# In-place softmax in a ring of eight units, with a longer lag and a new order on VectorE, in a cross-attention and FFN kernel

### Which function is being tuned?

```python
x = x + heads_out(softmax(mask(q(layernorm(x)) @ k(ctx).T / sqrt(32)))) @ v(ctx)) @ Wo.T + bo   # 16 heads of 32
h = relu(layernorm(x) @ W1 + b1)                                                                # 512 -> 2048
x = x + h @ W2 + b2                                                                             # 2048 -> 512
```

### What was edited?

A unit's scores, exponentials and scaled P now lie in one buffer of a ring of eight; before, they were read into `sc` (four units) and the exponentials went to `pr` (four units). P is transposed three slots behind. In each of its rounds VectorE first copies out what stands in PSUM from the slot before (`late`), then reads scores, then inverts. Both halves of a transposed x tile are made by VectorE; before, ScalarE made the high half. The steps of the projections, the x transposes and the P V products have other slots. The FFN weight steps of GpSimd are spread over the last two blocks, and the loads of the first FFN weights are issued one block earlier. At the start a third K product stands ahead of the first q product, and the splitting of Wq is divided three to one between ScalarE with VectorE, and GpSimd.

```diff
-LAG = 2
+LAG = 3
+DEPTH = 8
 STEPS = {
-    0: [("q", 1, 0, 1)], 1: [("q", 1, 1, 4)], 2: [("q", 2, 0, 2)], 3: [("q", 2, 2, 4), ("o", 0, 0, 1)],
-    4: [("o", 0, 1, 2)], 5: [("o", 0, 2, 4), ("q", 3, 0, 1)], 6: [("q", 3, 1, 2)], 7: [("q", 3, 2, 4)],
-    8: [("o", 1, 0, 1)], 9: [("o", 1, 1, 3)], 10: [("o", 1, 3, 4), ("o", 2, 0, 1)], 11: [("o", 2, 1, 3)],
-    12: [("o", 2, 3, 4)], 13: [("q0", 0, 0, 3)], 14: [("q0", 0, 3, 4), ("o", 3, 0, 1)], 15: [("o", 3, 1, 4)],
+    0: [("q", 1, 0, 1)], 1: [("q", 1, 1, 4)], 2: [("q", 2, 0, 3)], 3: [("q", 2, 3, 4)],
+    4: [("o", 0, 0, 1)], 5: [("o", 0, 1, 4)], 6: [("q", 3, 0, 2)], 7: [("q", 3, 2, 3)],
+    8: [("q", 3, 3, 4)], 9: [("o", 1, 0, 2)], 10: [("o", 1, 2, 4)], 11: [("o", 2, 0, 2)],
+    12: [("o", 2, 2, 4)], 13: [("q0", 0, 0, 3)], 14: [("q0", 0, 3, 4), ("o", 3, 0, 2)], 15: [("o", 3, 2, 4)],
 }
-X_SLOTS = {7: 0, 8: 1, 9: 2, 11: 3}
+X_SLOTS = {6: 0, 8: 1, 9: 2, 10: 3}
-PV_SLOTS = {2: 3, 6: 0, 10: 1, 14: 2}
+PV_SLOTS = {3: 3, 7: 0, 11: 1, 15: 2}
-APPLY_SLOTS = {5: 0, 6: 1, 7: 2, 9: 3}
-BIAS_SLOTS = {1: 0, 3: 1, 6: 2, 9: 3}
+APPLY_SLOTS = {5: 0, 7: 1, 8: 2, 9: 3}
+BIAS_SLOTS = {2: 0, 5: 1, 8: 2, 11: 3}
-W_SLOTS = {u: u - 2 for u in range(2, UNITS)}
+EARLY_W = {6 + n: n for n in range(4 * FREE_CHUNKS)}
+LATE_W = {10 + n: 4 * FREE_CHUNKS + n for n in range(6)}
...
+    def before_last(self):
+        return isinstance(self.i, int) and (self.i, self.b) == (PAIRS - 1, 0)
...
-        sc = sb("sc", [P, TILES, 4, KEYS])
-        pr = sb("pr", [P, TILES, 4, KEYS])
+        sc = sb("sc", [P, DEPTH, 4, KEYS])
...
-                if blk.last:
-                    sp.wait_ge(wq_ready, KC // 2)
-                    sp.wait_ge(wq_split, KC)
+                if blk.before_last():
+                    sp.wait_ge(wq_ready, KC - 1)
+                    sp.wait_ge(wq_split, 2)
...
-                        if blk.last and t == TILES - 1:
+                        if blk.before_last() and t == TILES - 1:
                             for m in range(STAGE, EARLY):
                                 sp.wait_ge(w_step, 4 * (m - STAGE + 1))
                                 load_chunk(m)
...
-            pe.wait_ge(wq_ready, KC // 2)
-            pe.wait_ge(wq_split, KC)
             pe.wait_ge(x_out, TILES)
+            k_product(2)
+            pe.wait_ge(wq_ready, KC - 1)
+            pe.wait_ge(wq_split, 2)
             job_steps(0, JOB_BANK[0], "q0", 0, 0, KC)
...
             def exps(blk, u):
-                j = u % 4
+                n = u % DEPTH
                 act.wait_ge(maxed, blk.at(UNITS, u + 1))
-                wait(act, turned, blk.at(UNITS, u - 3))
                 for t in range(TILES):
-                    last = act.activation(pr[:, j, t, :], sc[:, j, t, :], ACT.Exp, bias=neg_max[:, j, t:t + 1],
-                                          scale=-1.0, accum_out=row_sum[:, j, t:t + 1])
+                    last = act.activation(sc[:, n, t, :], sc[:, n, t, :], ACT.Exp, bias=neg_max[:, n, t:t + 1],
+                                          scale=-1.0, accum_out=row_sum[:, n, t:t + 1])
...
-                    if u in X_SLOTS:
-                        t = X_SLOTS[u]
-                        x_hi(blk.x_no(t), RING_BANK[RING.index(("x", t)) % 2], t, 1 - blk.b)
...
+            def x_both(no, src, t, par):
+                dve.wait_ge(x_done, no + 1)
+                dve.tensor_copy(xT_hi[par][:, :, t * P:(t + 1) * P],
+                                src[:, :].rearrange("p (k j) -> p k j", j=P)).then_inc(x_hi_done, 1)
+                x_lo(no, src, t, par)
...
             def attention(blk):
                 for u in range(UNITS):
                     c, j = divmod(u, 4)
-                    for ahead in COPIES[j]:
-                        copy(blk, 4 * c + ahead)
+                    if not (blk.first and u == 0):
+                        late(*blk.unit(u - 1))
+                    for ahead in READS[j]:
+                        read_scores(blk, 4 * c + ahead)
                     if u in STATS_SLOTS:
                         count(STATS_SLOTS[u], blk.at(16, 32))
                     if not (blk.first and u == 0):
                         invert(*blk.unit(u - 1))
                     if u in STATS_SLOTS:
                         mean(blk.at(TILES, TILES + STATS_SLOTS[u]), STATS_SLOTS[u])
-                    if not (blk.first and u == 0):
-                        late(*blk.unit(u - 1))
                     if u in APPLY_SLOTS:
                         normalise(APPLY_SLOTS[u], blk.at(1, 2))
...
-                    if blk.last and u in W_SLOTS:
-                        if W_SLOTS[u] == 4 * FREE_CHUNKS:
+                    if blk.before_last() and u in EARLY_W:
+                        make_weights(EARLY_W[u], EARLY_W[u] + 1)
+                    if blk.last and u in LATE_W:
+                        if u == min(LATE_W):
                             pool.wait_ge(job_done, blk.job("q", GROUPS - 1) + 1)
-                        make_weights(W_SLOTS[u], W_SLOTS[u] + 1)
+                        make_weights(LATE_W[u], LATE_W[u] + 1)
```

More of the change, by code:

```diff
@@ L64 @@
 STEPS = {
[4 rows of a table removed]
[4 rows of a table added]
 }
-X_SLOTS = {7: 0, 8: 1, 9: 2, 11: 3}
+X_SLOTS = {6: 0, 8: 1, 9: 2, 10: 3}
 JOBS = [(slot, kind, which) for slot in range(UNITS) for kind, which, _, end in STEPS[slot] if end == KC]
-PV_SLOTS = {2: 3, 6: 0, 10: 1, 14: 2}
+PV_SLOTS = {3: 3, 7: 0, 11: 1, 15: 2}
 STATS_SLOTS = {0: 0, 1: 1, 2: 2, 3: 3}
 RSTD_SLOT = 4
-APPLY_SLOTS = {5: 0, 6: 1, 7: 2, 9: 3}
-BIAS_SLOTS = {1: 0, 3: 1, 6: 2, 9: 3}
-COPIES = {0: (0, 1), 1: (2,), 2: (3,), 3: ()}
+APPLY_SLOTS = {5: 0, 7: 1, 8: 2, 9: 3}
+BIAS_SLOTS = {2: 0, 5: 1, 8: 2, 11: 3}
+READS = {0: (0, 1), 1: (2,), 2: (3,), 3: ()}
 KV_SLOTS = {0: "k", 1: "v"}
 WO_SLOTS = {6 + n: n for n in range(2 * KC)}
-W_SLOTS = {u: u - 2 for u in range(2, UNITS)}
 FREE_CHUNKS = 2
+EARLY_W = {6 + n: n for n in range(4 * FREE_CHUNKS)}
+LATE_W = {10 + n: 4 * FREE_CHUNKS + n for n in range(6)}
 EARLY = STAGE + 2
@@ L201, in build @@
         rstd = sb("rstd", [P, TILES])
-        neg_max = sb("neg_max", [P, TILES, 4])
-        row_sum = sb("row_sum", [P, TILES, 4])
-        row_inv = sb("row_inv", [P, TILES, 4])
+        neg_max = sb("neg_max", [P, DEPTH, 4])
+        row_sum = sb("row_sum", [P, DEPTH, 4])
+        row_inv = sb("row_inv", [P, DEPTH, 4])
         xn = sb("xn", [P, TILES, D])
@@ L516, in turn @@
                 for t in range(TILES):
-                    last = pe.transpose(dst[:, t * P:(t + 1) * P], pr[:, u % 4, t, :], ident[:, :])
+                    last = pe.transpose(dst[:, t * P:(t + 1) * P], sc[:, u % DEPTH, t, :], ident[:, :])
                 last.then_inc(turned, 1)
@@ L581, in attention @@
                     if blk.first and KV_SLOTS.get(u) == "k":
-                        k_product(2)
                         k_product(3)
@@ L651, in _ @@
             up(0, 1)
+            turn(end, 2)
             p_v(end, GROUPS - 1, late_by=1)
@@ L710, in _ @@
             act.wait_ge(in_wq, 16)
-            for k in range(KC // 2):
+            for k in range(KC - 1):
                 act.activation(wq_hi[:, k, :], wq_raw[:, k, :], ACT.Copy).then_inc(wq_hi_done, 1)
@@ L809, in _ @@
             k_out(1)
+            k_out(2)
             q_out(0, JOB_BANK[0], 0, 0)
@@ L823, in late @@
                     t = X_SLOTS[u]
-                    x_lo(blk.x_no(t), RING_BANK[RING.index(("x", t)) % 2], t, 1 - blk.b)
+                    x_both(blk.x_no(t), RING_BANK[RING.index(("x", t)) % 2], t, 1 - blk.b)
                 for kind, which, job, n in blk.jobs(u):
@@ L834, in late @@
                 if blk.first and KV_SLOTS.get(u) == "k":
-                    k_out(2)
                     k_out(3)
@@ L841, in invert, with read_scores @@
             def invert(blk, u):
-                t = u % TILES
+                n = u % DEPTH
                 dve.wait_ge(exped, blk.at(UNITS, u + 1))
-                wait(dve, scaled, blk.at(UNITS, u - 3))
-                dve.reciprocal(row_inv[:, t, :], row_sum[:, t, :]).then_inc(inverted, 1)
-            def copy(blk, u):
+                dve.reciprocal(row_inv[:, n, :], row_sum[:, n, :]).then_inc(inverted, 1)
+            def read_scores(blk, u):
                 c, j = divmod(u, 4)
                 dve.wait_ge(scored, blk.at(UNITS, 4 * c + 4))
-                wait(dve, exped, blk.at(UNITS, u - 3))
+                wait(dve, turned, blk.at(UNITS, u + 1 - DEPTH))
                 if u == 0:
@@ L856, in copy @@
                     last = dve.tensor_tensor_reduce(
-                        sc[:, j, t, :], S_BANK[j][:, t * KEYS:(t + 1) * KEYS], mask_bias[:, blk.b, t, :],
-                        -1.0, 3.4e38, ALU.add, ALU.min, neg_max[:, j, t:t + 1])
+                        sc[:, u % DEPTH, t, :], S_BANK[j][:, t * KEYS:(t + 1) * KEYS], mask_bias[:, blk.b, t, :],
+                        -1.0, 3.4e38, ALU.add, ALU.min, neg_max[:, u % DEPTH, t:t + 1])
                 last.then_inc(maxed, 1)
@@ L951, in scale @@
```

(18 more changed lines are left out.)

### What does the profiler show before the change?

The page is one execution under the profiler, slowest core; times in us unless marked ns, Lnnn a source line. Parts: engine busy times, 40 slices in busy tenths (PEclk is TensorE's granted clock), DMA queues, the critical chain, the costliest instruction groups (busy, mean ns, idle before and its releaser), DMA issues.

```text
span 1149.2 us, 18308 instructions
## 1 busy us (share of the span) xinstructions
PE 1082.6 (94%) x5988; PEld 855.1 (74%) x5988; DVE 502.2 (44%) x1800; ACT 409.4 (36%) x1379; POOL 332.7 (29%) x316
## 2 busy tenths in 40 slices
PE   7978989889889879999999999999999999999998
PEld 6556666666666548888888888888888888888887
DVE  3657676676676623434224224224324224323222
ACT  1578787887878740111111111111111111111110
POOL 2356455464554877921001001001001000100100
PEclk8989999999999979999999999999999999999999
DMA  9011221222212337203003003003003003001001
GB/s 320 1 47 38 84 84 54 82 61 83 84 56 84 102 92 217 77 1 110 1 1 110 0 0 110 0 0 110 0 0 110 0 0 108 2 0 49 25 1 37
DMA packets 46192, 67.10 MB, mean 58 GB/s; under 512 B 4272, under 2 KB 17072, under 8 KB 46128
## 3 DMA queue, kind: packets, MB, share of 16 engines
q1 hardware_dynamic: 45696, 66.34, 17.6%
q10 hardware_dynamic: 432, 0.01, 0.0%
HBM read 49.56 MB, written 16.78 MB: 58 GB/s over the span
## 4 chain that ended last, share of the span: by engine, by line
PE 73%; issue 10%; POOL 9%; DVE 4%; DMA 2%; ACT 1%; SPq 0%; POOLq 0%; DVEq 0%
PE bank L457 22%; PE bank L459 22%; PE bank L458 22%; POOL pr L955 6%; DVE sc L856 2%; PE bank L485 2%; PE bank L506 2%; PE bank L517 2%; POOL res L942 1%; PE bank L527 1%; DMA wq_raw<-in_wqT 1%; DMA w_stage<-in_w 1%; POOL mask_bias L948 1%; PE bank L535 1%; POOL rstd L938 0%
## 5 line engine op out<-in xcount | busy, mean ns | idle before, releaser
L736 ACT ACTIVATE h_raw<-bank,b_col 128x512 f32<-128x512 f32 x128 | 88.2, 690 | 592.8 <-PE bank L459 592.8
L886 DVE CAST h_hi<-h_raw 128x512 fp32r<-128x512 f32 x128 | 63.5, 496 | 459.5 <-ACT h_raw L736 459.5
L692 ACT ACTIVATE pr<-sc,neg_max 128x128 f32<-128x128 f32 x512 | 198.4, 391 | 66.8 <-DVE neg_max L856 66.8
L457 PE MATMUL bank<-w_chunk,h_lo 128*128 128x512 f32 x512 | 200.6, 392 | 0.0
L457 PE MATMUL bank<-xT_hi,w_chunk 128*128 128x512 f32 x512 | 200.1, 391 | 0.0
L459 PE MATMUL bank<-xT_hi,w_chunk 128*128 128x512 f32 x512 | 199.8, 390 | 0.0
L458 PE MATMUL bank<-xT_lo,w_chunk 128*128 128x512 f32 x512 | 199.8, 390 | 0.0
L459 PE MATMUL bank<-w_chunk,h_hi 128*128 128x512 f32 x512 | 199.4, 390 | 0.0
L458 PE MATMUL bank<-w_chunk,h_hi 128*128 128x512 f32 x512 | 199.3, 389 | 0.0
L955 POOL TENSOR_TENSOR pr<-pr,row_inv 128x512 f32<-128x512 f32 x128 | 134.6, 1052 | 176.4 <-DVE row_inv L845 176.4
L942 POOL TENSOR_TENSOR res<-res,b_row 128x512 f32<-128x512 f32 x32 | 45.4, 1451 | 411.5 <-DMA res<-x_between 411.5
(11 more groups left out here) (60 smaller groups left out, 1275.9 us busy)
## 6 DMA issues: line engine op xcount, KB each, us to landing
xn<-in_x SPq DMA_DIRECT2D x32, 256.0 KB, 2.6
res<-in_x SPq DMA_DIRECT2D x32, 256.0 KB, 2.7
x_between<-res SPq DMA_DIRECT2D x32, 256.0 KB, 2.5
xn<-x_between SPq DMA_DIRECT2D x32, 256.0 KB, 2.6
w_stage<-in_w SPq DMA_DIRECT2D x32, 256.0 KB, 3.8
res<-x_between SPq DMA_DIRECT2D x32, 256.0 KB, 3.0
out<-res SPq DMA_DIRECT2D x32, 256.0 KB, 2.2
mask_sb<-in_mask SPq DMA_DIRECT2D x8, 256.0 KB, 3.0
```

The source lines that it names most:

```text
L457: pe.matmul(out_ap, a_lo, b_hi, start=start, stop=False)
L692: last = act.activation(pr[:, j, t, :], sc[:, j, t, :], ACT.Exp, bias=neg_max[:, j, t:t + 1], scale=-1.0, accum_out=row_sum[:, j, t:t + 1])
L736: act.activation(h_raw[:, m % 2, :], UP_BANK[m % 2][:, :], ACT.Relu, bias=b1_col[:, m:m + 1]).then_inc(relued, 1)
L886: dve.tensor_copy(h_hi[:, m % 2, :], h_raw[:, m % 2, :]).then_inc(hi_done, 1)
```

### How long did it take before?

| what | value |
|---|---|
| time, median of 3 runs | 1148.54 us (1148.02 to 1149.47) |
| the profiled execution | 1150.99 us, span 1149.2 us |
| TensorE busy | 1082.6 us (94%) |
| VectorE, ScalarE, GpSimd busy | 502.2, 409.4, 332.7 us |
| TensorE busy from 480 to 1149 us (the FFN) | 665.93 of 669 us |
| 240 to 280 us (attention): TensorE, VectorE, ScalarE, GpSimd | 35.20, 27.40, 33.00, 20.84 of 40 us |
| scores of successive groups begin at | 246.64, 258.79, 271.06, 282.77 us |
| all waits of TensorE from 80 to 390 us, by the view of waits | 35.0 us |
| TensorE before the first q product (from 16.31 us) | 4.84 us without a matmul on the chain |
| TensorE clock granted, 410 to 420 us | 0.50 |

### Did it help?

Faster: a run takes 2.7% less time than it did.

The changed kernel takes 1117.1 us as the median of four runs (1115.18 to 1121.91), beside 1148.28 us for the kernel before; the ratio is 0.9734 with a 95% interval of 0.9707 to 0.9762. The forecast was 1120 us.

The account below looks back on a forecast made before the run. TensorE was taken to set the attention pace only in part, with ScalarE nearly as tight. From 1148.5 us, 19 (seven blocks), 6 (end) and 3 (start) come off, giving 1120.5; predicted 1120 us, range 1106 to 1136.

Parts of the forecast that it names:

- Step 1: Attention blocks: TensorE's 9.3 + 9.3 us wait for x's low half comes from VectorE's order; the new order removes it.
- Step 2: Attention blocks: TensorE's 7.8 us wait for GpSimd's scaled P is covered by the third slot of lag.
- Step 3: Attention groups: the loop keeps 1.5 to 2 us ScalarE idle per group; 2.7 of 5.4 us per block come back.
- a wait that was forecast: Attention blocks: P V products will still wait for the last P copy; no size given.
- Step 4: Attention blocks: ScalarE, idle 44.7 us for row maxima, is nearly as tight as TensorE; the change returns 14.1 us of x copies.
- Step 5: End of attention: FFN weight load a block earlier, 6 us; start: K product moved and Wq split, about 3 us.

### Why the forecast time came out right, and which of its reasons did not

The time was right: 1120 us was forecast, with 1106 to 1136 around it, and 1117.1 us was measured (ratio 0.9734, interval 0.9707 to 0.9762). One of its reasons was wrong, two of its terms were too small, and one step had no effect of its own.

**The main cause.** The 31.2 us come from the two ends, which gave 12.5 us when they were changed alone on the kernel before (1135.5 us), and from the attention blocks, which leaves them 18.7 us. In the blocks the largest cause that is shown is the order of VectorE's work. TensorE's transposes and P V products share two PSUM banks, and each waits until VectorE or ScalarE has emptied the bank. VectorE takes its work in order. Before, its round began with the next scores, for which it stood idle 51.3 us between 80 and 360 us, while transposed x lay finished in PSUM behind it and TensorE waited 18.6 us for that bank and that x. The change empties PSUM first. With all else that it changes there, a steady block (the mean of the six in the middle) is shortened from 47.30 to 44.73 us. The new order on VectorE, with GpSimd's mask bias made two slots earlier, is what a run shows of this by itself: put alone into the kernel before, the two gained 9.3 us (1139.4 us) and took a block to 45.85 us. The changed kernel cannot do without the order: with the old one put back into it the time was 1193.6 us, and TensorE waited 44.5 us in 280 for oT's low half alone. These 76 us are not what the order gained, though. In the new slots oT's low half falls in VectorE's rounds that read a new group; in the old slots it did not, and TensorE waited 4.0 us for it in the same stretch. The Trainium skill, on the page "PSUM — Partial Sum Buffer" (Engine vs sequencer instructions), says that the queues of ScalarE, VectorE and GpSimd are strict first in, first out. The trace agrees: with oT's low half placed behind the score reads, VectorE waited 2.43 us for scores although ScalarE's oT copy was done at 247.55 us, and began the low half only at 250.53 us.

**Step 1: the wait for x's low half is one of order, not of work.** Right for the kernel before, and the q product's wait is gone. In the changed kernel the new slots do it as well: with VectorE's old order put back there no x wait was listed, as the x copies now fall in rounds that read no new group. The new x slots were not tried alone on the kernel before. And the order is not enough. Put alone into the kernel before, it took the x waits from 18.6 to 3.6 us and still gained only 3.6 us (1145.9 us), because VectorE then stood 2.4 us a block at the mask bias, which GpSimd made in the last slot. With the mask bias two slots earlier the gain was 9.3 us (1139.4 us). The prediction did not weigh this edit, slot 13 for slot 15 on GpSimd, which is among the lines that the diff above leaves out; without it the order gains little.

**Step 2: the third slot of lag covers the wait for scaled P.** That wait did fall, from 4.5 to 0.8 us between 80 and 360 us, but the lag brought nothing of its own that can be told: with lag two and the x transposes in other slots than the P V products, the changed kernel took 1119.1 us (ratio to before 0.9744, 0.9726 to 0.9761), with 13.9 us of waits for scaled P and 3.2 us of others. The longer lag trades these for waits for P copies and x.

**Step 3: half of the gain is lost to a loop of oT copy, oT low half, score read and exponential.** This is the step that failed. Its number held: 2.7 us a block were forecast, and 2.57 us a steady block came (15.43 us in six; the first block gained 5.35 us, but it also lost a K product to the start). As far as the loop goes, that is luck. Its signs were there too: VectorE's wait for the oT copy rose from 6.7 to 33.2 us, and ScalarE still waits some 2 us per group for its maxima. But oT's low half does not hold the score reads up, and ScalarE waits for scores that TensorE has not made earlier. One group of the changed kernel, on TensorE and on VectorE:

```profile
250.09 1.17 PE L510 MATMUL bank<-kT,qT 32*128 32x128 f32 x32
251.60 0.29 DVE L862 CUSTOM_DVE_ANT_0 sc<-bank,mask_bias 128x128 f32<-128x128 f32 x1
```

VectorE reads the scores 0.34 us after their end. Over all 32 groups it is 0.30 to 0.50 us in the changed kernel and 0.30 to 0.51 us in the kernel before, so the loop adds next to nothing there. Taking the loop apart gained nothing either. With lag two and no P V product in the slot before a new group, the time was the same (1119.1 us); with oT's low half moved behind the reads, 51 us were lost (1168.2 us), by a larger wait that took its place. The half that is not gained is made of other waits of TensorE: from 80 to 370 us it waits 9.4 us for P copies (7.6 us of it before P V products, a wait that was forecast) and 9.5 us for x, which has to be normalised or copied out first.

**Step 4: ScalarE is nearly as tight as TensorE, and the x copies taken from it are room.** Not so. With x's high half back on ScalarE the time was 1116.5 us, the same, and TensorE's waits were even fewer (14.5 for 18.5 us in 280). ScalarE's idle time before the exponentials is slack that it can fill.

**Step 5: the two ends, 6 and 3 us.** Right in kind, too small: 12.5 us were measured with the ends alone. At the end the load of FFN weights is off the chain, as forecast; from the first group of the last block to the end it is 9.0 us less in the trace, 4.0 of them between the last scores and the first FFN matmul (16.58 and 12.58 us) and most of the others in the block ahead of that. At the start the first scores come 6.06 us earlier, not 3. Two things were left out there. GpSimd made the mask bias ahead of its part of the split of Wq: it waited 5.89 us for the mask, worked 2.13 us, and began to split at 17.16 us; its split ended at 21.05 us, just ahead of the q product. With the split first it began at 13.45 us. And the clock: the first q product began at 21.15 us and now begins at 17.50 us, and its twelve matmuls took 5.5 us where they now take 3.1 us, at 0.43 and 0.23 us each. That is the step from 1.2 to 2.4 GHz; the granted clock from 20 to 25 us, the third number from the end of these rows, was 0.51 and is 1.00:

```profile
20.00:25.00 5.00, 3.85 (x9) 3.11 (x10) 0.00 (x0) 0.00 (x0) 1.05 (x1) 0.51 1.05 389
20.00:25.00 5.00, 4.06 (x47) 3.23 (x45) 2.79 (x18) 1.07 (x5) 0.00 (x0) 1.00 1.04 384
```

The Trainium skill, on the page "TensorE: Matmul & The Clock Gate" (What's actually happening), has these two levels, the lower one for an engine that has been idle; the trace agrees, for 4.84 us without a matmul on the chain stood ahead of the slow product, and the third K product stands there now.

What stays open: order, mask bias and ends come to 9.3 + 12.5 = 21.8 us if their gains simply add, of 31.2 us. The other 9.4 us lie with the new slots, the ring of eight and how they act together, and no run parts them.

### What carries over to other kernels?

On an engine that takes its queue in order, put what frees a shared buffer ahead of what waits for the slowest producer, and look at its idle time for work that was ready behind the wait. Then look for what that engine reaches early: here the order gained 3.6 us until the mask bias had been moved as well, and 9.3 us after. A reason is not shown by a number that it gets right: one operation moved told more than the forecast's agreement to 3 us.

### What did the runs show of the hardware that was not expected?

TensorE's granted clock fell inside the attention blocks, in a run in which waits of 2 to 3 us came in most groups. With the old order put back into the changed kernel a P transpose waited 2.01 us up to 220.63 us. The columns of the second fence, from windows of 5 us, are span, then busy us of PE, PEld, DVE, ACT and POOL, then the granted clock, DMA share and GB/s.

```profile
220.63 0.65 PE L521 MATMUL bank<-ident,sc 128*128 128x128 f32 x4 [2.01 <-DVE oT_lo L792]
```

```profile
215.00:220.00 5.00, 3.62 (x48) 2.02 (x47) 3.17 (x21) 3.24 (x15) 0.59 (x1) 1.00 0.22 57
220.00:225.00 5.00, 4.37 (x19) 3.70 (x20) 4.97 (x18) 2.80 (x13) 3.46 (x3) 0.66 0.22 54
225.00:230.00 5.00, 5.00 (x34) 3.47 (x32) 4.14 (x13) 4.26 (x18) 3.33 (x3) 1.00 0.32 101
```

The clock is 0.66 in the 5 us behind the wait, and 0.87 to 0.93 in each 40 us from 80 to 360 us. A wait of that length does not always go with it. In the changed kernel there was one of 2.59 us up to 214.39 us, and with lag two and the x transposes in other slots than the P V products one of 2.80 us up to 215.40 us, and the windows of 5 us on both sides stand at 1.00. The kernel before had two waits of 1.58 us a block at 1.00 throughout (250.72 and 262.87 us, in windows of 40 us). What makes the difference is not shown. In the run with the old order the blocks are 10.1 us longer than in the changed kernel, and the waits make 5.8 us of it (8.7 us a block, from 44.5 of 280 us, for 3.0, from 18.5). The lower clock is the likely source of the rest; no run parts it.
